# One tile in every second turn of an edge-gather kernel: 128 row loads by SP in place of one GpSimd gather

## The edit

In turns 2, 4, ... 24 the last tile of the group in slot 14 is no longer gathered by GpSimd. SP loads its 128 rows one by one in that turn and the one before it: in every group step of turns 1 to 24 it reads four node numbers from the new table `row_src` and starts four transfers of one row each into the new tile `row_kv`. ScalarE copies `row_kv` into the ring in two halves of 64 partitions, after its steps 6 and 12 of the even turn. VectorE waits for these copies before the group in slot 14. The loops of SP and ScalarE take two turns per pass instead of one, and SP reads the window starts of four groups with one call instead of one by one. The diff, cut to its core:

```diff
...
@@ -21,6 +21,8 @@
 BLK = 480
 LAG = 5
 SHIFT = 8
+ROW_GROUP = 14
+ROW_STEP = 4
 REACH = 640
 HALF = 128
 FAR = -(1 << 20)
@@ -105,6 +107,8 @@
         rel_t = sb("rel_t", [P, NT])
         dst_t = rel_t[:, :].bitcast(I32)
         first_t = sb("first_t", [P, NG], I32)
+        row_src = sb("row_src", [P // ROW_STEP, ROW_STEP * (TURNS // 2 - 1)], I32)
+        row_kv = sb("row_kv", [P, KV])
         ident = sb("ident", [P, P])
         centre = sb("centre", [P, P])
         ones = sb("ones", [P, 1])
@@ -215,6 +219,9 @@
 
         ea_landed = [sem(f"ea_landed{s}") for s in range(EARS // QUAD)]
         win_landed = [sem(f"win_landed{s}") for s in range(EARS)]
+        rows_named = sem("rows_named")
+        row_landed = [sem(f"row_landed{k}") for k in range(2)]
+        row_free = [sem(f"row_free{k}") for k in range(2)]
         kv_landed = [sem(f"kv_landed{s}") for s in range(SLOTS)]
         lift_turned = sem("lift_turned")
         lift_copied = sem("lift_copied")
@@ -325,6 +332,10 @@
 
             return isinstance(n, int) and n < count
 
+        def by_rows(n):
+
+            return n % SLOTS == ROW_GROUP and n // SLOTS % 2 == 0 and 2 <= n // SLOTS < TURNS - 1
+
         def tiles_of(n):
 
             return LAST_TILES if isinstance(n, int) and n == NG - 1 else TILES
@@ -410,6 +421,7 @@
                     sp.wait_ge(rel_made, 1)
                     sp.dma_start(rel_rows.rearrange("g e -> (g e)").rearrange("(p c) -> p c", p=P), rel_r).then_inc(rel_stored, 16)
             sp.dma_start(src_t[:, soon:NT], src[:, soon:NT]).then_inc(idx_landed[2], 16)
+            sp.dma_start(row_src[:, :], src_rows).then_inc(rows_named, 16)
 
             def stray_loads(quad):
                 for k in range(QUAD):
@@ -444,13 +456,24 @@
                 four = ea[:, half * QUAD:(half + 1) * QUAD, :].rearrange("p s e -> p (s e)")
                 sp.dma_start(four, edgeT[ds(quad, 1), :, :].rearrange("a d e -> (a d) e")).then_inc(ea_landed[half], 16)
 
-            def load_range(t, u):
+            def numbers(where, most):
+                _, values = nc.values_load_multi_w_load_instructions(where, engines=[sp.engine], min_val=0, max_val=most)
+                return values
+
+            def load_range(t, u, node):
                 _, s, n = group(t, u)
-                node = sp.value_load(first_t[0:1, ds(n, 1)], min_val=0, max_val=N - WIN)
                 if not early(n, EARS):
                     sp.wait_ge(qe_ready, n - EARS + 1)
                 sp.dma_start(q_win[:, s % EARS, :], q_parts[ds(node * PARTS, ROWS), :]).then_inc(win_landed[s % EARS], 16)
 
+            def load_rows(t, u, half):
+                k = half * SLOTS + u
+                if u == 0:
+                    sp.wait_ge(row_free[half], t - half)
+                for i, row in enumerate(numbers(row_src[k:k + 1, ds((t - half) * 2 - 2, ROW_STEP)], N - 1)):
+                    p = k * ROW_STEP + i
+                    sp.dma_start(row_kv[p:p + 1, :], kv_rows[ds(row, 1), :]).then_inc(row_landed[half], 16)
+
             def load_finished_z(t, n0, size):
 
                 sp.wait_ge(z_turned, t)
@@ -461,7 +484,7 @@
                 sp.wait_ge(h_done, t)
                 sp.dma_start(xs[:, 0:size], xT[:, ds(n0, size)]).then_inc(fin_x, 16)
 
-            def edge_turn(t):
+            def edge_turn(t, half=None):
                 turn = t if isinstance(t, int) else None
                 for u in range(SLOTS):
                     if u == 0:
@@ -475,7 +498,10 @@
                     if u % QUAD == 0:
                         load_places(t, u)
                         load_edges(t, u, t * (SLOTS // QUAD) + u // QUAD)
-                    load_range(t, u)
+                        nodes = numbers(first_t[0:1, ds(group(t, u)[2], QUAD)], N - WIN)
+                    load_range(t, u, nodes[u % QUAD])
+                    if half is not None:
+                        load_rows(t, u, half)
                     if u == 15 and turn not in (0, TURNS - 1):
                         sp.wait_ge(q_lo, t + 3)
                         sp.dma_start(q_block(t * BLK + 2 * BLK), q_st[0:BLK // TILES, 0].rearrange("p j k d -> p j (k d)")).then_inc(q_stored, 16)
@@ -483,8 +509,12 @@
             sp.wait_ge(rel_stored, 16)
             edge_turn(0)
             sp.wait_ge(z_zeroed, 16)
-            with sp.Fori(1, TURNS - 1) as t:
-                edge_turn(t)
+            sp.wait_ge(rows_named, 16)
+            for s in range(KVB):
+                sp.wait_ge(kv_stored[s], stores_into(s))
+            with sp.Fori(1, TURNS - 2, 2) as t:
+                edge_turn(t, 0)
+                edge_turn(t + 1, 1)
             edge_turn(TURNS - 1)
 
             for u in range(PIECES):
@@ -563,7 +593,7 @@
                     pool.wait_ge(idx_landed[2], 16)
                 if n >= SLOTS:
                     pool.wait_ge(agg_ready, n - SLOTS + 1)
-                for j in range(tiles_of(n)):
+                for j in range(TILES - 1 if by_rows(n) else tiles_of(n)):
                     pool.indirect_dma_start(
                         out=kv[:, s, j, :], out_offset=None, in_=kv_rows,
                         in_offset=bass.IndirectOffsetOnAxis(ap=src_t[:, n * TILES + j:n * TILES + j + 1], axis=0),
@@ -685,7 +715,13 @@
                 rows = kv[:, room_of(g), 0:2, :].rearrange("p j d -> p (j d)")
                 nc.scalar.copy(rows, late_ps[0][:, :]).then_inc(proj_low, 1)
 
-            def edge_turn(t):
+            def keep_rows(t, half):
+                room, lo = room_of(ROW_GROUP), half * HALF // 2
+                act.wait_ge(row_landed[half], 16 * HALF // 4 * t)
+                act.wait_ge(agg_ready, (t - 1) * SLOTS + ROW_GROUP + 1)
+                nc.scalar.copy(kv[lo:lo + HALF // 2, room, TILES - 1, :], row_kv[lo:lo + HALF // 2, :]).then_inc(row_free[half], 2)
+
+            def edge_turn(t, kept=False):
                 turn = t if isinstance(t, int) else None
                 left = SLOTS if turn == TURNS - 1 else 2 * SLOTS
                 for u in range(SLOTS):
@@ -704,6 +740,8 @@
                             z_spread(t, QP)
                     if u + 4 < left:
                         place(t, u, 4)
+                    if kept and u in (6, 12):
+                        keep_rows(t, u // 12)
                     if turn == 0 and u + 1 + AHEAD < LIFT:
                         late_copy(u + 1 + AHEAD)
 
@@ -716,8 +754,11 @@
             for u in range(4):
                 place(0, u, 0)
             edge_turn(0)
-            with act.Fori(1, TURNS - 1) as t:
+            for half in range(2):
+                act.sem_inc(row_free[half], 1)
+            with act.Fori(1, TURNS - 2, 2) as t:
                 edge_turn(t)
+                edge_turn(t + 1, True)
             edge_turn(TURNS - 1)
             z_shift(TURNS, LASTB // TILES)
             z_spread(TURNS, LASTB // TILES)
@@ -1221,7 +1262,10 @@
                         dve.wait_ge(proj_low, CHUNKS + n + 1)
                         dve.wait_ge(proj_high, CHUNKS + n + 1)
                     else:
-                        dve.wait_ge(kv_landed[room], 16 * (TILES * go + tiles_of(n)))
+                        by_pool = (TILES - 1) * (t + 1) + (t + 3) // 2 if s == ROW_GROUP else TILES * go + tiles_of(n)
+                        dve.wait_ge(kv_landed[room], 16 * by_pool)
+                        if s == ROW_GROUP and turn != 0:
+                            dve.wait_ge(row_free[1], t // 2 * 2 + 1)
                     dve.wait_ge(qe_ready, n + 1)
                     tiles = tiles_of(n)
                     rows = kq[:, 0:tiles, :]
@@ -1359,6 +1403,7 @@
         "x": x,
         "xT": np.concatenate([x, np.zeros((wide, P), x.dtype)]).T,
         "src": src_p.reshape(-1, P).T,
+        "src_rows": src_p.reshape(-1, SLOTS, TILES, P)[2::2, ROW_GROUP, TILES - 1, :].reshape(-1, P // ROW_STEP, ROW_STEP).transpose(1, 0, 2).reshape(P // ROW_STEP, -1),
         "dst": dst_p.reshape(-1, P).T,
         "dst_rows": dst_p.reshape(P, -1),
         "first": dst_p[0::EG],
```

More of the change, by code:

```diff
@@ L30, with build @@
 LN_EPS = 1e-5
-def build(nc, x, xT, src, dst, dst_rows, first, first_tiles, edgeT, wq, wk, wv, we, gamma, beta, out):
+def build(nc, x, xT, src, src_rows, dst, dst_rows, first, first_tiles, edgeT, wq, wk, wv, we, gamma, beta, out):
     from contextlib import ExitStack
```

## What the kernel has to compute

```python
Q, K, V = x @ WQ, x @ WK, x @ WV          # (N, heads, 16)
Eh = edge_attr @ WE                       # (E, heads, 16)
score = exp(clip((K[src] * Q[dst] / sqrt(16) * Eh).sum(-1), -5, 5))
wV = segment_sum(V[src] * score, dst, N)
Z  = segment_sum(score, dst, N)
h  = x + wV / (Z + 1e-6)
y  = batch_norm(h) * gamma + beta         # over the nodes
out = layernorm(x + y)                    # over the features
```

## Baseline

| what | value |
|---|---|
| profiled execution's own time | 2593.36 us |
| its span | 2591.4 us |
| PE busy | 2049.3 us (79%) |
| DVE busy | 1648.9 us (64%) |
| POOL busy | 1612.2 us (62%) |
| ACT busy | 809.5 us (31%) |
| DMA queue q1, of SP's loads and stores | 27.9% of 16 engines |
| DMA queue q0, of the gathers | 27.4% of 16 engines |

### Its profile

The page is one execution under the profiler, slowest core; times in us unless marked ns, Lnnn a source line. Parts: engine busy times, 40 slices in busy tenths (PEclk is TensorE's granted clock), DMA queues, the critical chain, the costliest instruction groups (busy, mean ns, idle before and its releaser), DMA issues.

```text
span 2591.4 us, 43778 instructions
## 1 busy us (share of the span) xinstructions
PE 2049.3 (79%) x12797; PEld 1845.8 (71%) x12797; DVE 1648.9 (64%) x3734; ACT 809.5 (31%) x1876; POOL 1612.2 (62%) x1698
## 2 busy tenths in 40 slices
PE   8678778778788778778787778788877878878877
PEld 7567677677777677777776767777766767767776
DVE  5466666666666566666566666666666666666687
ACT  2333323223323233223233323322322332332335
POOL 7566666666666666666666666666666666666614
PEclk9785656566556566566556665565556665665588
DMA  9655555555555555555555555555555545555563
GB/s 340 227 165 175 160 170 178 158 168 184 153 175 177 165 163 177 168 166 170 173 170 176 164 172 168 175 162 169 179 157 175 179 148 180 176 164 165 174 205 102
DMA packets 190769, 451.68 MB, mean 174 GB/s; under 512 B 91454, under 2 KB 98958, under 8 KB 176656
## 3 DMA queue, kind: packets, MB, share of 16 engines
q1 hardware_dynamic: 111648, 235.56, 27.9%
q0 software_dynamic: 78960, 214.67, 27.4%
HBM read 420.10 MB, written 29.98 MB: 174 GB/s over the span
## 4 chain that ended last, share of the span: by engine, by line
PE 34%; DVE 31%; issue 16%; another core or an unknown queue 13%; DVEq 4%; ACT 1%; DMA 0%; POOL 0%; SPq 0%; POOLq 0%; ACTq 0%
PE eh_ps L887 10%; PE agg_ps L895 10%; DVE kq L1235 7%; DVE ssum L1238 7%; DVE ring L1083 5%; PE qe_ps L877 5%; DVE kq L1229 4%; PE agg_ps L897 4%; DVEq L1162 3%; DVE onehot L1158 2%; PE aux_ps L905 1%; DVE acc L1172 1%; DVE z_live L1173 1%; PE agg_ps L782 1%
## 5 line engine op out<-in xcount | busy, mean ns | idle before, releaser
L567 POOL DMA_INDIRECT ring<-kv_rows,src_t x1613 | 1528.6, 948 | 877.6 <-remote 424.7
L887 PE MATMUL eh_ps<-we_sb,ea 128*128 128x128 f32 x3322 | 802.4, 407 | 233.2 <-issue 120.4
L887 PEld LDWEIGHTS eh_ps<-we_sb,ea 128*128 128x128 f32 x3322 | 691.9, 302 | 296.3 <-issue 168.6
L895 PEld LDWEIGHTS agg_ps<-onehot,ring 128*128 128x128 f32 x3322 | 658.8, 289 | 209.1 <-issue 200.4
L895 PE MATMUL agg_ps<-onehot,ring 128*128 128x42 f32 x3322 | 662.2, 365 | 165.0 <-issue 118.6
L1229 DVE TENSOR_TENSOR kq<-ring,qe_ps 128x512 f32<-128x512 f32 x416 | 283.8, 682 | 710.0 <-remote 526.0
L651 ACT ACTIVATE qe_ps<-sclip 128x32 f32<-128x32 f32 x416 | 83.6, 201 | 1615.9 <-DVE sclip L1240 992.7
L1235 DVE TENSOR_TENSOR kq<-kq,eh_ps 128x512 f32<-128x512 f32 x416 | 285.8, 687 | 60.3 <-DVE kq L1229 11.9
L645 ACT ACTIVATE ohT<-ohT,ones 126x512 bf16<-126x512 bf16 x416 | 300.1, 721 | 13.5
L643 ACT ACTIVATE ohT<-rel_wide,minus_w 126x512 bf16<-126x512 bf16 x416 | 295.2, 710 | 0.1
L1238 DVE TENSOR_REDUCE ssum<-kq 128x32 f32<-128x512 f32 x416 | 285.0, 685 | 14.3
(11 more groups left out here) (163 smaller groups left out, 876.3 us busy)
## 6 DMA issues: line engine op xcount, KB each, us to landing
ea<-in_edgeT SPq DMA_DIRECT2D x104, 1024.0 KB
rel_wide<-rel_rows SPq DMA_DIRECT2D x104, 512.0 KB
ring<-kv_rows,src_t POOLq DMA_INDIRECT x1613
q_win<-q_rows SPq DMA_DIRECT2D x416, 31.5 KB
kv_rows<-ring SPq DMA_DIRECT2D x24, 512.0 KB
q_rows<-q_st SPq DMA_DIRECT2D x27, 360.0 KB
ring<-in_xT SPq DMA_DIRECT2D x12, 512.0 KB, 6.4
xs<-in_xT SPq DMA_DIRECT2D x25, 240.0 KB
```

Of the source, the lines that this page charges most:

```text
L567: pool.indirect_dma_start(out=kv[:, s, j, :], out_offset=None, in_=kv_rows, in_offset=bass.IndirectOffsetOnAxis(ap=src_t[:, n * TILES + j: ...
L887: last = pe.matmul(eh_ps[s % 2][:, j * P:(j + 1) * P], ea[:, s % EARS, j * P:(j + 1) * P], we_sb[:, :], start=True, stop=True)
L895: pe.matmul(msg_ps[s % 2], kv[:, room_of(s), j, D:KV], onehot[:, s % 8, j, :], start=(j == 0), stop=(j == tiles_of(n) - 1))
```

## Timing with the edit

The kernel now needs 17.5% more time.

The changed kernel takes 3049.9 us (median of ten runs, 3033.66 to 3070.66) against 2594.73 us: 1.1754 times as long, with a 95% interval of 1.1716 to 1.1793. That is 455 us more, well outside the range that the prediction gave. The profiled execution took 3075.47 us, a little more than the longest of the ten.

What follows compares the result with a forecast made beforehand. The prediction took the path of the gather to bound the edge loop. From 2594.73 us, a gain of 17.9 us (11.4 if only instructions count) less 3 to 5 us for contention and late rows led to 2582 us, range 2566 to 2606.

Steps and rivals of the forecast that it cites:

- the path of the gather: Edge loop: GpSimd issues, software queue lands, VectorE's first product takes each tile; claimed as the bound, 1.49 us per tile.
- 526.0 us of VectorE's waits: VectorE's first product: 526.0 of 710.0 us idle until a releaser the trace can't name, taken for landing gathers.
- the forecast of the gain: GpSimd's gathers: 12 of 1613 taken off, 17.9 us at 1.49 us each, or 11.4 us at 0.948 us each.
- the price on SP: SP, per quad: sixteen transfers of 0.35 us and one more value load, about 7 us against 10.8 us of waiting.
- The way to slower: SP becomes the pace: 1.6 us per row, 25 us per quad, about 3,950 us; chance of slower 0.22.
- ScalarE's copies: ScalarE: its copies of the loaded rows were claimed to fall into its idle time; no size given.
- The reserve for contention and late rows: Set against the gain from fewer gathers: some 3 to 5 us lost to contention and late rows.

## Review

### Why the prediction was wrong

**The main cause.** SP became the engine that sets the pace. To load rows one by one it must, in every group step (its work for one group of four tiles), read four node numbers, bound each and work out four addresses, and start four transfers. That took the time for a quad, SP's work for four groups, from 23.3 to 27.9 us. SP's waits for edge room (a free buffer for the next quad's edge features), 1128.3 us before, fell to 46.8 us, and ScalarE then waited 1332.4 us for places that SP loaded too late. With all transfers kept but the numbers and computed addresses taken out, the kernel took 2594.29 us, against 2594.2 us before; with the numbers kept and three of four transfers taken out, 2627.7 us. Either half about fits into SP's spare time; both together do not.

**What bounds the kernel before: misread.** The prediction held the path of the gather to be the bound in the edge loop, and took 526.0 us of VectorE's waits, whose releaser the trace can't name, for gathers that had yet to land. The trace of the kernel before contradicts it. GpSimd's gathers and TensorE's sums up to 2000 us, and what the queue of the gathers had moved by then (packets, MB, share):

```profile
L567 POOL DMA_INDIRECT ring<-kv_rows,src_t x1289 | 1221.6, 948 | 703.5 <-remote 337.2 <-issue 332.1 <-PE agg_ps L897 29.5
...
L895 PE MATMUL agg_ps<-onehot,ring 128*128 128x42 f32 x2560 | 514.1, 366 | 122.0 <-issue 95.0 <-DVE ring L1083 26.2
...
q0 software_dynamic: 63322, 171.97, 28.4%
```

With the twelve groups of the setup, which GpSimd does not gather on this line, 1289 tiles make 334 groups, while 2560 matmuls, eight to a group, make 320 sums. Up to 1026 us it was 632 tiles and 156 sums, 170 groups against 156. So GpSimd stays 14 groups ahead in a ring of 16 rooms; a gather that set the pace would have lost its lead. Nor were its rows on their way for long: the queue had 15,638 of its 78,960 packets left at 2000 us, at 48 packets a tile (twelve gathers less moved 576 packets less) 326 tiles, where 324 of the 1613 gathers were left. All but some two tiles had started to move, so VectorE did not wait for gathers to land. What its unnamed waits are, and what bounds the edge loop instead, stays open.

The number forecast from this path came out near all the same. With twelve gathers taken off and no row loads in their place the kernel took 2572.53 us, 21.7 us less than before, where the forecast of the gain was 17.9 us, at 1.49 us a gather. As the gather did not set the pace, that is luck as far as the runs show; the same kernel also reads its window starts by four and loops over two turns, and which of these gives the 21.7 us was not isolated.

**The step that failed: the price on SP.** This step decided the outcome. The prediction put the added work at about 7 us per quad, from sixteen transfers of 0.35 us and one more value load, set it against 10.8 us of SP's waiting, and concluded that SP keeps ahead. Measured, SP's work per quad went from 12.5 us (23.3 less 10.8) to 27.3 us (27.9 less 0.6 of waiting): 14.8 us more. Two things were missing in the term:

- A transfer whose address comes from a register costs more than its own span. In the kernel run without gathers from the third turn on, the four transfers of a step start 0.43 us apart, of which the transfer is 0.23 to 0.28 us and the rest the address. Reading four numbers is one load of 0.46 us and eight bounding instructions, together 1.6 us (1323.86 to 1325.47 us of that trace). Sixteen transfers and five such reads, less the four single reads of before (put at 0.9 us each, my estimate from the same pieces: one load and one pair of bounds), come to 6.9 + 8.0 - 3.6 = 11.3 us. That alone is more than the 10.8 us that were free.
- The price was taken as fixed, and it is not. Beside the gathers a step takes 6 to 7 us in many places, without them 3.9 us. When GpSimd gathered nothing from the third turn on, the kernel with all its row loads took 2250.13 us. That SP's pace varies could be read before the change: the prediction took one row, 6.35 us for four window loads, and the next three of that timeline, with no wait of SP in them, run from 5.83 to 9.86 us:

```profile
1039.80 9.86 SPq L452 DMA_DIRECT2D q_win<-q_rows  x4
...
1064.20 5.83 SPq L452 DMA_DIRECT2D q_win<-q_rows  x4
...
1087.18 9.22 SPq L452 DMA_DIRECT2D q_win<-q_rows  x4
```

The Trainium skill ("DMA: Bandwidth & Descriptors", Latency and other measured facts) puts the floor of a `tensor_load` at about 600 ns; here the load takes 0.46 us and the first bounding instruction starts 0.49 us after the load does, under that floor, and the measurement decides. So the load itself was not the surprise, but what follows it was.

**The way to slower was named, but too narrowly.** The prediction's strongest rival was SP setting the pace, at 1.6 us per row and about 3,950 us, with 0.22 as the chance of slower. It was the right mechanism under a condition that was too hard: an average of 0.9 us per row (14.8 us over sixteen) was enough to pass the spare time, and the loss came out at a third of that rival's. With an estimate of 7 us against a mean of 10.8 us read from the waits, the margin did not carry a chance of 0.60 for faster.

**What was right, and a smaller miss.** ScalarE's copies fell into idle time (the kernel without row loads but with the copies is faster than before). The reserve for contention and late rows, 3 to 5 us, was too small: the same transfers with fixed addresses cost 21.8 us against the kernel without them, while SP still had 739.7 us of waiting to spare. What costs this was not isolated.

### What to carry to other kernels

An engine that only starts transfers shows no busy time; its load is read from its waits and from the time between its issues, and a move of work onto it is priced with every register instruction that the addresses need. Compare that with its spare time in the stretch, at the speed it has beside the other engines' transfers, and treat a margin of a third, which was not enough here, as none. And before work is taken off an engine as the bound, look at its lead: GpSimd was 14 groups ahead in a ring of 16, so its gathers were not what VectorE waited for.

The Trainium skill ("Perfetto Trace Analysis", Optimizing DMA Performance) counts the sequencer of the engine that issues the transfers among what a kernel can be bound on, with a track solid with DMA slices as its sign. The trace of the kernel after agrees in part: SP's lines hold 53% of the chain while the two big queues fill 23.7% and 23.6% of the DMA engines, but the largest of these lines, 23% of the chain, reads and bounds numbers and starts no transfer.

### What was not expected of the hardware

SP ran the same instructions at two speeds: 3.9 us per group step with no gathers beside it, and 6 to 7 us where GpSimd was gathering, in stops of about 0.70 us that hit register instructions as well as transfers. The trace of the changed kernel shows both speeds by itself: a median of 4.0 us in its 62 steps without a gather, 6.1 us in the 191 with gathers for over half of the step. Whether GpSimd's issuing or the gathers' data does this was not told apart, as the kernel without gathers takes away both. One stretch speaks for the issuing: from 1163.76 to 1171.67 us the gathers' queue still filled 12.6% of the DMA engines, GpSimd gathered for only 0.51 us, and two steps took 4.0 and 3.9 us.
